# Earlier inverse transform in the MLP, the last tile's x1 work over two FFN tiles, and two MLP products woven into the FFN

**Trace summary.** The page is one execution under the profiler, slowest core; times in us unless marked ns, Lnnn a source line. Parts: engine busy times, 40 slices in busy tenths (PEclk is TensorE's granted clock), DMA queues, the critical chain, the costliest instruction groups (busy, mean ns, idle before and its releaser), DMA issues. The chain is left out here.

```text
span 957.0 us, 11722 instructions
## 1 busy us (share of the span) xinstructions
PE 915.7 (96%) x4072; PEld 749.0 (78%) x4072; DVE 692.1 (72%) x1012; ACT 422.6 (44%) x688; POOL 245.9 (26%) x201
## 2 busy tenths in 40 slices
PE   5999999999999999989998999899999998999995
PEld 5988888888888888868886888687777777877874
DVE  7978798889777632858286933456679897698796
ACT  5533424343345434434443443235356645546545
POOL 1200000000012107300730073007933343443444
PEclk9999999999999999999999999999999999999998
DMA  7112221303248512525242467331031222023002
GB/s 254 45 58 97 110 88 68 123 28 132 110 152 303 183 41 82 176 93 193 88 165 98 187 228 285 123 113 63 26 85 45 89 45 88 0 45 83 7 1 88
DMA packets 65228, 102.56 MB, mean 107 GB/s; under 512 B 37152, under 2 KB 39200, under 8 KB 63264
## 3 DMA queue, kind: packets, MB, share of 16 engines
q1 hardware_dynamic: 51072, 56.41, 17.7%
q10 hardware_dynamic: 9504, 28.84, 8.4%
q0 software_dynamic: 4608, 16.78, 4.9%
HBM read 65.32 MB, written 36.70 MB: 107 GB/s over the span
## 5 line engine op out<-in xcount | busy, mean ns | idle before, releaser
L1560 PE MATMUL ps<-rhs,arena 128*128 128x512 f32 x576 | 224.9, 390 | 0.5 <-DVE arena L1094 0.3
L1562 PE MATMUL ps<-rhs,arena 128*128 128x512 f32 x576 | 224.6, 390 | 0.0
L1561 PE MATMUL ps<-rhs,arena 128*128 128x512 f32 x576 | 224.5, 390 | 0.0
L1433 DVE SCALAR_TENSOR_TENSOR praw<-ps,gus,praw 128x512 f32<-128x512 f32 x264 | 183.6, 744 | 54.8 <-PE ps L1720 51.4
L1174 DVE TENSOR_TENSOR hid<-act_h,hid 128x512 fp32r<-128x512 f32 x64 | 52.2, 815 | 139.1 <-ACT hid L787 139.1
L1719 PE MATMUL ps<-rhs,arena 128*128 128x512 f32 x352 | 140.4, 399 | 7.0 <-DVE praw L1433 4.7
L1720 PE MATMUL ps<-rhs,arena 128*128 128x512 f32 x352 | 137.3, 390 | 0.0
L1560 PEld LDWEIGHTS ps<-rhs,arena 128*128 128x128 f32 x576 | 108.6, 189 | 24.0 <-issue 1.1
L1561 PEld LDWEIGHTS ps<-rhs,arena 128*128 128x128 f32 x576 | 108.5, 188 | 22.9
L1562 PEld LDWEIGHTS ps<-rhs,arena 128*128 128x128 f32 x576 | 108.3, 188 | 22.7
L743 ACT ACTIVATE ev<-ps 128x512 f32<-128x512 f32 x96 | 56.7, 596 | 114.3 <-PE ps L1562 100.5
(11 more groups left out here) (189 smaller groups left out, 1371.7 us busy)
## 6 DMA issues: line engine op xcount, KB each, us to landing
praw<-w_d POOLq DMA_DIRECT2D x18, 512.0 KB, 3.9
wrk<-w_d POOLq DMA_DIRECT2D x14, 512.0 KB, 4.6
gu_d<-gu_out ACTq DMA_DIRECT2D x11, 512.0 KB, 2.9
dn_d<-dn_out ACTq DMA_DIRECT2D x11, 512.0 KB, 2.9
arena<-gu_d ACTq DMA_DIRECT2D x11, 512.0 KB, 3.4
arena<-dn_d ACTq DMA_DIRECT2D x11, 512.0 KB, 4.2
stage<-xT_d SPq DMA_DIRECT2D x4, 1024.0 KB, 5.0
spill_t<-wrk SPq DMA_DIRECT2D x8, 512.0 KB, 3.1
```

What stands on the lines that cost most here:

```text
L1433: stt(acc(t, j, i), ps[:, bank[t][name, j, g]], gus[:, 2 * j + i, g:g + 1], acc(t, j, i), ALU.mult, ALU.add).then_inc(dve_c, VC.step(f"{na ...
L1560: nc.tensor.matmul(o, w_h, x_h, start=first, stop=False)
L1561: nc.tensor.matmul(o, w_h, x_l, start=False, stop=False)
L1562: return nc.tensor.matmul(o, w_l, x_h, start=False, stop=last)
```

**Timings so far.**

| | before |
|---|---|
| median of 3 runs | 957.92 us (957.68 to 960.94) |
| profiled execution, its own time / span | 958.87 us / 957.0 us |
| TensorE busy | 915.7 us (96%) |
| TensorE weight loads busy | 749.0 us (78%) |
| VectorE busy | 692.1 us (72%) |
| ScalarE busy | 422.6 us (44%) |
| GpSimd busy | 245.9 us (26%) |
| mean granted TensorE clock | 0.993 |

**Computes.**

```python
# x: 2048 rows of 512
x_hat = fft(x); q = x @ Wq; k = fft(x @ Wk); v = fft(x @ Wv)
x_hat = x_hat + cumsum(conj(fft(q)) * k * v, axis=rows)
source = x @ Ws
t_args = conj(fft(source)) * x_hat
tr = concat([t_args.real, t_args.imag], -1)            # 1024 wide in the reference
h = relu(tr @ W1 + b1) @ W2 + b2                       # hidden 2048
x_hat = x_hat + fft(x @ Wt) * complex(h[:d], h[d:]) - fft(source) * t_args
x1 = layernorm(x + real(ifft(x_hat)))
gate_up = x1 @ dequant_fp4(gate_up).T                  # I = 1408 each
y = (silu(gate) * up) @ dequant_fp4(down).T
out = layernorm(x1 + y / rms(y))
```

**Modification.** In the MLP tiles "re", "im" and "power" move from behind blocks 9, 10, 11 to behind 8, 9, 10. The steps that read them are queued behind the same block and no longer one block later (s0/s1 with "re", im1 and d0/d1 with "im"), and the z splits, the power and the norm move up with them; the reciprocal of the norm is done in two halves. The next tile's operand is split inside block 15 and not after it. The last MLP tile leaves out its last two w2 blocks; they are multiplied in FFN tile 0, blocks 0 and 1, between the gate and up products. The x1 work of the last tile starts later in FFN tile 0 and runs into tiles 1 and 2; its spectra are read from the decode's output buffers and the FFN's rows are kept in `ev` and not in `wrk`. The layer norm of the finished rows moves from blocks 0 and 1 of an FFN tile to block 6 of the same tile.

```diff
-PE_EXTRA = {9: ["re"], 10: ["im"], 11: ["power"]}
-ACT_EXTRA = {3: ["zhi0"], 5: ["sq0"], 7: ["zhi1"], 9: ["sq1"], 10: ["re1", "phi"], 11: ["im1"], 12: ["vcp", "std"]}
-DVE_EXTRA = {4: ["zlo0"], 8: ["zlo1"], 9: ["pow_r", "pow_i", "pow"], 10: ["s0", "s1", "plo"],
-             11: ["d0", "d1", "minus", "plus"], 12: ["rstd"], 13: ["norm0", "norm1"], 14: ["turn0", "turn1", "turn2", "turn3"]}
-
-
-POOL_C = {0: Z_STEPS[:1], 1: Z_STEPS[1:3], 2: Z_STEPS[3:6], 3: Z_STEPS[6:10], 4: Z_STEPS[10:12], 5: Z_STEPS[12:15], 6: Z_STEPS[15:]}
-PE_C = {0: {8: ["re"], 9: ["im"]}, 1: {0: ["power"]}}
-ACT_C_EARLY = {0: {9: ["re1"], 10: ["im1"]}, 1: {1: ["vcp"]}}
-ACT_C_LATE = {0: {4: ["zhi0"], 5: ["sq0"], 7: ["zhi1"], 8: ["sq1"], 9: ["phi"]}, 1: {1: ["std"]}}
-DVE_C_EARLY = {0: {9: ["s0", "s1"], 10: ["d0", "d1"]}}
-DVE_C_LATE = {0: {5: ["zlo0"], 7: ["zlo1"], 8: ["pow_r", "pow_i", "pow"], 9: ["plo"]}, 1: {1: ["rstd"], 3: ["turn0", "turn1"], 4: ["turn2", "turn3"]}}
-DVE_C_BETWEEN = {1: {(0, 1): ["minus"], (0, 2): ["plus"], (2, 1): ["norm0"], (2, 2): ["norm1"]}}
+PE_EXTRA = {8: ["re"], 9: ["im"], 10: ["power"]}
+ACT_EXTRA = {3: ["zhi0"], 5: ["sq0"], 6: ["zhi1"], 7: ["sq1"], 8: ["re1", "phi"], 9: ["im1"], 10: ["vcp", "std"]}
+DVE_EXTRA = {4: ["zlo0"], 6: ["zlo1"], 7: ["pow_r", "pow_i", "pow"], 8: ["s0", "s1", "plo"],
+             9: ["d0", "d1", "minus", "plus"], 10: ["rstd0", "rstd1"], 11: ["norm0", "norm1"],
+             13: ["turn0", "turn1", "turn2", "turn3"]}
+
+
+Z_PER_BLOCK = (0, 0, 3, 3, 3, 3, 3, 3, 2)
+POOL_C = {j: Z_STEPS[sum(Z_PER_BLOCK[:j]):sum(Z_PER_BLOCK[:j + 1])] for j in range(len(Z_PER_BLOCK))}
+PE_C = {0: {10: ["re"]}, 1: {0: ["im"], 3: ["power"]}}
+ACT_C_EARLY = {0: {10: ["sq1"]}, 1: {0: ["re1"], 1: ["im1"], 4: ["vcp"]}}
+ACT_C_LATE = {0: {6: ["zhi0"], 7: ["sq0"], 9: ["zhi1"]}, 1: {0: ["phi"], 5: ["std"]}}
+DVE_C_EARLY = {1: {0: ["s0", "s1"], 1: ["d0", "d1"]}}
+DVE_C_LATE = {0: {6: ["zlo0"], 9: ["zlo1"], 10: ["pow_r", "pow_i", "pow"]}, 2: {3: ["turn0", "turn1"], 4: ["turn2", "turn3"]}}
+DVE_C_BETWEEN = {1: {(0, 2): ["plo"], (3, 1): ["minus"], (3, 2): ["plus"], (6, 1): ["rstd0"], (6, 2): ["rstd1"]},
+                 2: {(1, 1): ["norm0"], (1, 2): ["norm1"]}}
...
-        act += [f"relu{j}", f"hi{j}"] + (["tev2", "tev3"] if j == 0 else []) + ACT_EXTRA.get(j, [])
+        act += [f"relu{j}"] + ([f"rhi{k}" for k in range(KT)] if j == NH - 1 else [])
+        act += [f"hi{j}"] + (["tev2", "tev3"] if j == 0 else []) + ACT_EXTRA.get(j, [])
+        dve += [f"rlo{k}" for k in range(KT)] if j == NH - 1 else []
         dve += [f"lo{j}"] + DVE_EXTRA.get(j, [])
     pe += [f"w2_{NH - 2}", f"w2_{NH - 1}"]
-    act += [f"rhi{k}" for k in range(KT)]
-    dve += [f"rlo{k}" for k in range(KT)]
...
-        y_c = ev[:, 0:KT]
+        y_c, z_c = ev[:, 0:KT], ev[:, KT:2 * KT]
         last_h = acc(NT - 1, NI - 2, 0)
+        u_c, g_c = gu_out[:, :].bitcast(F32), dn_out[:, :].bitcast(F32)
...
+            sp.wait_ge(st_gu, 16 * NI)
+            sp.wait_ge(st_dn, 16 * NI)
+            load_u(NT - 1, 0, u_c)
+            load_g(NT - 1, 0, g_c)
             sp.wait_ge(dve_b, VB.at(NT - 1, "rlo3"))
-            load_spectra(NT)
             load_x1t(1)
-
-            sp.wait_ge(pe_b, PB.at(NT - 1, f"w2_{NH - 1}"))
+            sp.wait_ge(last_t, KT)
             rows(residual_c, 0, ld_res)
+            sp.wait_ge(pool_b, GB.at(NT, "z_ir0"))
+            load_g(NT - 1, 1, g_c)
+            sp.wait_ge(pool_b, GB.at(NT, Z_DONE[0]))
+            load_u(NT - 1, 1, u_c)
             sp.wait_ge(dve_c, VC.at(0, "rlo3"))
             load_x1t(2)
-            store_x1(NT - 1)
-            for t in range(2, NT):
-                sp.wait_ge(dve_c, VC.at(t - 1, "z3"))
-                rows(residual_c, t - 1, ld_res)
-                sp.wait_ge(dve_c, VC.at(t - 1, "rlo3"))
-                if t + 1 < NT:
-                    sp.wait_ge(st_x1t, stored(NT))
-                    load_x1t(t + 1)
-                else:
-                    rows(stage, t, ld_last)
+
+            sp.wait_ge(dve_c, VC.at(1, "z3"))
+            rows(residual_c, 1, ld_res)
+            sp.wait_ge(dve_c, VC.at(1, "rlo3"))
+            store_x1t(NT - 1)
+            sp.wait_ge(st_x1t, stored(NT))
+            load_x1t(3)
+            store_x1b(NT - 1)
+
+            def store_rows(t, one):
                 for s in range(KT):
-                    sp.wait_ge(dve_c, VC.at(t, f"norm{s}"))
-                    sp.dma_start(out_v[t - 2, s], wrk[:, s]).then_inc(st_out, 16)
-            for s in range(KT):
-                sp.wait_ge(rows_norm, s + 1)
-                sp.dma_start(out_v[NT - 2, s], wrk[:, s]).then_inc(st_out, 16)
+                    sp.wait_ge(*one(s))
+                    sp.dma_start(out_v[t, s], z_c[:, s]).then_inc(st_out, 16)
+
+            store_rows(0, lambda s: (dve_c, VC.at(2, f"norm{s}")))
+            sp.wait_ge(dve_c, VC.at(2, "z3"))
+            rows(residual_c, 2, ld_res)
+            sp.wait_ge(dve_c, VC.at(2, "rlo3"))
+            rows(stage, 3, ld_last)
+            store_rows(1, lambda s: (dve_c, VC.at(3, f"norm{s}")))
+            store_rows(NT - 2, lambda s: (rows_norm, s + 1))
...
                     steps = beside.get(j, [])
                     if j:
-                        gated(t, j - 1, steps[:1] if j > 1 and len(steps) > 1 else [])
-                        if j > 1 and len(steps) > 1:
-                            steps = steps[1:]
+                        gated(t, j - 1)
                     elif t:
                         gated(t - 1, NI - 1)
-                    spectra(NT, steps)
+                    spectra(NT, steps, True)
...
+            def next_operand(t):
+                act.wait_ge(ld_stage, t * 16 + 16 * (NT + 2))
+                act.wait_ge(pe_b, PB.at(t, f"w1_{NH - 1}"))
+                for k in range(KT):
+                    nc.scalar.activation(rhs[:, 0, k], stage[:, k], ACT.Copy).then_inc(act_b, AB.step(f"rhi{k}"))
+
             def relu(t, j):
                 act.wait_ge(pe_b, PB.at(t, f"w1_{j}"))
                 act.wait_ge(dve_b, VB.at(t, f"lo{j - 1}") if j else VB.at(t - 1, f"lo{NH - 1}"))
                 nc.scalar.activation(act_h[:, :], ps[:, 4 + j % 2], ACT.Relu,
                                      bias=consts[:, C_B1 + j:C_B1 + j + 1]).then_inc(act_b, AB.step(f"relu{j}"))
+                if j == NH - 1:
+                    next_operand(t)
                 act.wait_ge(act_b, AB.at(t, f"relu{j}"))
...
-                    act.wait_ge(pe_b, PB.at(t - 1, f"w2_{NH - 1}"))
+                    act.wait_ge(*((last_t, m + 1) if t == NT else (pe_b, PB.at(t - 1, f"w2_{NH - 1}"))))
...
-                    if (t, j) == (0, 0):
-                        t_out(NT, range(KT))
+                    if (t, j) == (0, 2):
+                        t_out(NT, range(3, KT))
...
+                    if (t, j) == (0, 1):
+                        t_out(NT, range(3))
...
+                    if t > 1 and j == 5:
+                        act.wait_ge(dve_c, VC.at(t - 1, "aggr3"))
+                        nc.scalar.activation(std_rows[:, :], mv[:, :, 1], ACT.Sqrt, bias=consts[:, C_EPS:C_EPS + 1]
                                              ).then_inc(act_c, AC.step("std"))
...
-                if name == "rstd":
+                if name[:4] == "rstd":
+                    cols = slice(HALF * int(name[-1]), HALF * int(name[-1]) + HALF)
                     dve.wait_ge(act_b, AB.at(t, "std"))
-                    nc.vector.reciprocal(std_bc, std_bc).then_inc(dve_b, step)
+                    nc.vector.reciprocal(std_bc[:, cols], std_bc[:, cols]).then_inc(dve_b, step)
...
-            def mlp(t, beside, after):
+            def mlp(t, beside):
                 for j in range(NH):
+                    if j == NH - 1:
+                        next_operand(t)
                     if (t, j) != (0, 0):
                         hidden_lo(t, j)
-                    if j < NH - 1:
-                        beside(j)
-                after(t)
-                beside(NH - 1)
+                    beside(j)
...
-                if j == 6:
+                if j == 7:
                     residual(t)
-                elif j in (7, 8):
-                    layer_stat(t, 2 * j - 14)
-                    layer_stat(t, 2 * j - 13)
+                elif j in (8, 9):
+                    layer_stat(t, 2 * j - 16)
+                    layer_stat(t, 2 * j - 15)
...
-                        if t >= 2 and (j, g) == (0, 1):
-                            norm_factors(t)
-                        if t >= 2 and j == 0:
-                            layer_norm(t, g - 1)
-                        if t >= 2 and (j, g) == (1, 1):
-                            layer_norm(t, 3)
+                        if t > 1 and j == 6 and g in (1, 2):
+                            if g == 1:
+                                norm_factors(t)
+                            layer_norm(t, 2 * g - 2)
+                            layer_norm(t, 2 * g - 1)
```

(116 more changed lines are left out.)

1 line of the change is left out of this document (removed).

**Estimate beforehand.** TensorE, 96% busy, was taken to bound the kernel where the change acts. The terms summed as 957.9 - 12.1 - 3.6 - 2.6 + 3 = 942.6 us; the prediction was 942.5 us, range 937 to 949.

**Effect.** New time over old: 0.9889, so faster.

| | before | changed |
|---|---|---|
| median | 959.08 us (957.68 to 960.94, 4 runs) | 948.50 us (947.76 to 949.51, 4 runs) |
| profiled execution's own time / span | 958.87 / 957.0 us | 948.15 / 946.3 us |
| ratio to before | 1 | 0.9889, 95% interval 0.9866 to 0.9912 |
| TensorE busy | 915.7 us | 912.4 us |
| mean granted TensorE clock | 0.993 | 0.994 |

The account below looks back on a forecast made before the run.

Parts of the forecast that it names:

- The MLP waits: Three MLP tiles: TensorE's waits for s0/s1 (8.1 us) and im1 (4.0 us) in the inverse transform all go, 12.1 us.
- The clock: Two MLP tiles at mean granted clock 0.98 over 90 us: 1.8 us each return once the pauses go, 3.6 us.
- The woven products: First two FFN blocks: woven w2 products fill TensorE's time while VectorE makes six sums, about 2.6 us back.
- GpSimd's fuller block: FFN tile 0: six GpSimd blocks of about 7.0 us against TensorE's 6.3 us, adding 2 us.
- The end of FFN tile 0: Where FFN tile 0 ends: VectorE's longer queue adds 1 us.
- case for a slower kernel: MLP and FFN: decode collision, kept clock drops and a tile junction stall give about 962 us; chance of slower 0.02.
- the tile junction: Part of the slower case: TensorE stalls by 6 us at the tile junction.
- the decode collision: Part of the slower case: earlier inverse collides with weight decode on ScalarE and VectorE, stalling two tiles by 5 us each.
- the clock drops that stay in the MLP: Part of the slower case: the clock drops of the two MLP tiles are kept, 3.6 us.
- FFN forecast: FFN: 2.6 us back by woven products, against 2 us added for GpSimd and 1 us for VectorE's queue.

**Why the prediction was right about the MLP and wrong about the FFN.**

**The outcome.** Moving the inverse transform's readers right behind it, one block ahead of the next use, is the main cause: the MLP tables alone, with the FFN as before, took 942.05 us against 958.5 us. The whole change, 948.50 us, gave 6.4 us of that back, chiefly by one wait of 5.7 us at the end of FFN tile 0. The forecast was 942.5 us in a range of 937 to 949. The time lies 0.5 us inside the upper edge: the MLP's part came out as forecast, the FFN's did not, and the range was just wide enough to hold that miss.

**The MLP waits: right.** It was said that "im" stood behind the next block's lo and "power" behind the next relu, 8.1 + 4.0 us over three tiles, and that both would go. The changed kernel has neither, and with the MLP tables alone the three tiles lasted 90.43 us each, with no gap in them, in place of 96.51, 96.31 and 94.93 us. The third, whose clock had not dropped, gained 4.5 us, so the waits were worth 13.5 us over three tiles and not 12.1.

**The clock: right, a little over-sized.** The two middle tiles had a granted clock of 0.98 over 90 us, read as 1.8 us each and 3.6 us together. In the kernel before, TensorE ran at half of full speed, 1.2 GHz, in these two stretches (the 0.51 is the granted clock):

```profile
417.50:421.00 3.50, 3.50 (x10) 2.70 (x9) 1.66 (x5) 0.00 (x0) 0.00 (x0) 0.51 0.09 34
513.00:516.50 3.50, 3.03 (x7) 2.45 (x8) 2.67 (x6) 0.00 (x0) 0.00 (x0) 0.51 0.38 110
```

The pauses of 2.7 us ended at 416.97 and 513.47 us, so the first stretch began 0.5 us after its pause and the second 0.4 us before its pause was over. The third tile had the same pauses, 2.7 and 1.3 us, and no drop. It was 1.6 and 1.4 us shorter than the other two, and with the pauses gone all three last the same, so the drops cost 3.0 us, not 3.6. The Trainium skill, page "TensorE: Matmul & The Clock Gate", Part 1, says that the gate follows how busy TensorE has been and that its watch does not restart with the kernel; three equal pauses of which two came with a drop agree with that and do not prove it. 12.1 + 3.6 = 15.7 us were forecast for the MLP, and the part alone measured 16.5 us. The sum fits better than its terms, as one was too small and the other too large.

**The woven products: right mechanism, over-sized.** VectorE's six sums (4.04 us) were to be covered by more matmuls, for 2.6 us. Blocks 1 and 2 of FFN tile 0 lost all their standing, 0.76 and 1.05 us, 1.8 us in all. The 2.6 us did not follow from the two figures given with it, 4.04 us of sums against 3.6 us of matmuls: they make 0.4 us a block.

**GpSimd's fuller block: right.** It was said that three z steps behind mul and lo, with the wait for hi no longer filled, make 7.0 us against TensorE's 6.3 us and cost 2 us more. The trace has 7.0 to 7.3 us from mul to mul, and the wait for lo went from 1.2 to 3.4 us, 2.2 us more. With one z step put back between mul and lo, and still three to a block, that wait was 0.3 us and the kernel took 944.53 us, 4.0 us less than the changed one. Not all of the 4.0 us is a cost of the change: 0.3 us is also less than the 1.2 us of the kernel before, and an MLP tile that the step does not touch was 1.8 us shorter in this trace.

**The end of FFN tile 0: the step that failed.** It was priced at 1 us for "VectorE's longer queue", without following one chain through it. The new order puts "re" behind the last block of the tile, where VectorE also splits four operands and still has the power sums to make. TensorE's two waits for the unfold were 5.7 and 0.5 us where they had been 1.5 and 0.5 us, and half clock around the end of the long one took another 1.4 us or so: 5.6 us more, not 1. (Block by block it is 6.0 us: 7.9 us lost in block 10 of tile 0 and block 0 of tile 1, where the block with this wait had lost 1.9.) With the power sums, and the last z split and squares that they need, one block earlier and "re" where it was, the wait was 2.5 us, the clock stayed at 1.00, and the kernel took 943.36 us. The forecast's case for a slower kernel had a stall of 6 us at "the tile junction" among three troubles; that one came nearly in full, the two others, the decode collision and the clock drops that stay in the MLP, did not.

A second part of this step has nothing to do with the queue's length. The kernel before let TensorE run seven matmuls, 1.8 us, behind "re" before it waited; the changed one ran none, since the PSUM banks are numbered anew in each tile and the first gate product of tile 1 falls on a bank that "re" holds. The traces show that the seven matmuls are missing, and the kernel's text gives the reason; no run changed the numbering, so what it is worth is not shown.

**What was not in the sum.** Two smaller things moved in opposite directions. The end of FFN tile 1 lost a wait of 2.7 us. In the kernel before, ScalarE loaded one table for the norm's square root and another for silu just there, and TensorE then waited for VectorE's sums:

```profile
786.42 1.28 ACT L1025 ACT_TABLE_LOAD   x1
...
790.20 1.28 ACT L961 ACT_TABLE_LOAD   x1
791.50 0.63 ACT L961 ACTIVATE act_h<-praw 128x512 f32<-128x512 f32 x1
792.03 1.14 ACT L992 ACTIVATE rhs<-stage 128x512 fp32r<-128x512 f32 x2
...
797.45 0.50 PE L1719 MATMUL ps<-rhs,arena 128*128 128x512 f32 x1 [2.68 <-DVE praw L1433]
```

The loads are not the main cause. The same kernel had the same two loads, as close to the tile's end, in tile 2, and there the first product of the next tile began 0.38 us after the start of the matmul before it, where 0.23 us is usual:

```profile
863.79 1.28 ACT L961 ACT_TABLE_LOAD   x1
...
865.63 1.14 ACT L992 ACTIVATE rhs<-stage 128x512 fp32r<-128x512 f32 x2
...
868.36 0.50 PE L1719 MATMUL ps<-rhs,arena 128*128 128x512 f32 x1
```

What differs, by the kernel's text, is again the bank. The power sum in tile 1 took one bank, which shifted the turn by one. So the first product of tile 2 needed the bank of tile 1's very last sum, which ended at 797.4 us. The first product of tile 3 needed one whose sum had three others behind it.

In the changed kernel tile 1 takes three banks more than its gate and up products and not one, which moves its last sum off the bank that the next tile starts with. Besides, the rows' square root is gone from there (it stands next to that of the rms in the next tile), and the first operand split stands ahead of silu:

```profile
778.40 1.27 ACT L966 ACTIVATE praw<-ps,gus 128x512 f32<-128x512 f32 x2 [2.53 <-PE ps L1741]
779.56 0.63 ACT L1007 ACTIVATE rhs<-stage 128x512 fp32r<-128x512 f32 x1
```

The wait is gone; what each of these did was not tried. An estimate from the trace: the last sum of tile 1 ends at 786.0 us there, 1.9 us after TensorE began tile 2, so with the old turn of the banks about 1.9 us of waiting would have been left. The Trainium skill, page "ScalarE: Activation LUTs", section "What ACT_TABLE_LOAD costs", gives 1283 ns for a load and a further drain of about 1380 ns for every switch. The 1.28 us agree. No such drain is seen here, since the load at 790.20 us follows an activation that ended at 790.19 us. Tile 2, the other way, stands 2.4 us longer, spread over its blocks 0, 2, 7 and 8, where it now holds the x1 norm and transposes and the rows' norm; the traces show the place, no run took it apart.

**The balance.** FFN forecast: -2.6 + 3 = +0.4 us. Stage by stage the traces give +5.5 us (about +6 at the end of tile 0, +2.2 for lo, +2.4 in tile 2, -1.8 by the woven products, -2.7 at the end of tile 1, the rest in small shifts). The measured times of the whole change and of the MLP part alone differ by 6.4 us.

**What to carry to other kernels.**

When a step is moved to a place with more room, write down for its reader what the in-order queues of all three engines hold ahead of it there: a wait of 2.7 us in the middle of each MLP tile was removed, and the same kind of wait grew from 1.5 to 5.7 us at the end of an FFN tile. Look too at which buffer the next product will ask for: here, by the kernel's text, two waits at tile ends hung on the bank with which the next tile starts. Judge a change of several parts by each part alone before keeping it: here one part alone was worth 16.5 us and the other cost 6.4 us, hidden in a total of 10.6 us. And a gap in a helper engine's queue, like GpSimd's 0.74 us between mul and lo, is capacity: with it filled again the kernel took 4.0 us less.

**What the runs showed of the hardware.**

A pause of TensorE costs more than its length, but not always. With pauses of 2.7 us the granted clock was halved for about 3.4 us in two of three MLP tiles of the kernel before, a loss of 1.6 and 1.4 us, and the third tile had the same pause and no drop. With the old MLP tables and the new FFN it was again two of three tiles, but the first and the third. With the MLP part alone, the pause of 2.7 us at the end of FFN tile 1 was followed by a drop (0.50 of full speed from 783.5 to 786.9 us of its trace), where the kernel before had the same pause and none. With the 5.7 us pause it was halved in all three kernels that had it, for 3.4 us in the changed one and 6.8 us in the two others, and the half clock began while TensorE still stood, 0.6 to 1.7 us before its next matmul. The 2.5 us pause that was left with the power sums moved had no drop. GpSimd took as long for a step on one partition (1.28 us, 1x512) as for one on 128 (1.29 us).
